# Causal masks added by VectorE instead of TensorE, issue lists of their own for every turn, padded transposes, and constants moved out of the head

## What was changed

It has four parts.

1. The matmul that added the mask in the three narrow units of each group is gone, with its constant. VectorE adds the mask there as in the wide units: one masked maximum for every head, two of 256 columns in each of two units and four of 128 in the third, in place of one reduction of 512 columns.
2. Every turn has lists of its own. They carry tasks of the element before past the turn's boundary (`-` before a task), and of two before (`--`). Turns were bound together before by lists that ended with their own work.
3. The transposes of the row maxima yield 80 rows where they yielded 48 and those of the coefficients 72 where they yielded 8; the rows added are zeros.
4. The picking matrix and a zeroed buffer, used in the tail alone, are made later by GpSimd (`pick0` to `pick3`).

```diff
+MAX_PLANES = 5
+COEF_WIDE = 72
 ORDER = {
+    "head": {
+        "pe": ("cond xt k q v gates"),
+        "dve": ("xs cond xn cols k q gates"),
...
-    "middle": {
-        "pe": ("s1.0.0 pv.0.1 s2.0.0 s2.0.1 s1.0.1 s2.0.2 pv.0.2 pv.0.3 s2.0.3 s2.0.4 s1.0.2 s1.0.3 s2.0.5 s2.0.6"
...
+    "turn1": {
+        "pe": ("xt -s2.3.0 -s1.3.6 -s2.3.1 -s1.3.7 -pv.3.1 -s1.3.8 -s2.3.2 -s1.3.9 -s2.3.3 -pv.3.2 -s1.3.10 -s2.3.4 "
+                 "-s2.3.5 s1.0.0 -pv.3.3 s1.0.1 -s2.3.6 -max.3 s1.0.2 -s2.3.7 -o.3 s1.0.3 -s2.3.8 s1.0.4 -s2.3.9 "
...
+        "dve": ("xs -s1.2.3 -s1.2.4 -s1.2.5 -s1.2.6 -s1.2.7 -s1.2.8 -s1.2.9 -s1.2.10 -s1.3.0 -s1.3.1 -s1.3.2 -s1.3.3 "
...
+TURNS = [("head", -1), ("first", 0), *((f"turn{b}", b) for b in range(1, B - 1)), ("final", B - 1), ("tail", B)]
+PROGRAM = {e: [turn_task(it, word) for plan, it in TURNS for word in ORDER[plan][e].split()] for e in ENGINES}
...
-        row_max = [sb(f"row_max{i}", [P, PARTS, GH, TT]) for i in range(2)]
+        row_max = [sb(f"row_max{i}", [P, MAX_PLANES, GH, TT]) for i in range(2)]
...
+            def tail_constants(part):
+
+                if part == 0:
+                    nc.gpsimd.memset(coef_parts[:, :, :], 0.0)
+                    nc.gpsimd.memset(pick[:, :, :, :], 0.0).then_inc(pick_step, 1)
+                else:
+                    pool.wait_ge(pick_step, part)
                     nc.gpsimd.affine_select(out=pick[:, :, :, :], in_=pick[:, :, :, :], compare_op=ALU.not_equal,
-                                            fill=1.0, base=-part * E, pattern=[[-2, FB], [0, DE], [-1, 2]],
-                                            channel_multiplier=1).then_inc(const_step, 1)
-                pool.wait_ge(const_step, 3 + PARTS)
+                                            fill=1.0, base=(1 - part) * E, pattern=[[-2, FB], [0, DE], [-1, 2]],
+                                            channel_multiplier=1).then_inc(pick_step, 1)
...
-                    if masked_by_max(a):
-                        if u == 0 and it == 0:
-                            dve.wait_ge(row_masked, 1)
-                        nc.vector.tensor_tensor_reduce(
-                            out=s1_bank[u % 2][:, 0:w], in0=s1_bank[u % 2][:, 0:w], in1=causal_row[:, T - w:T], scale=1.0,
+                    if u == 0 and it == 0:
+                        dve.wait_ge(row_masked, 1)
+                    for i in range(nh):
+                        scores = s1_bank[u % 2][:, w * i:w * (i + 1)]
+                        final = nc.vector.tensor_tensor_reduce(
+                            out=scores, in0=scores, in1=causal_row[:, T - w:T], scale=1.0,
                             scalar=MASKED, op0=ALU.add, op1=ALU.max,
-                            accum_out=row_max[s % 2][:, 0, h, qt].unsqueeze(1)).then_inc(s1_reduced, 1)
-                    else:
-                        nc.vector.reduce_max(row_max[s % 2][:, 0, h:h + nh, qt],
-                                             s1_bank[u % 2][:, 0:nh * w].rearrange("p (h k) -> p h k", h=nh),
-                                             AX_X).then_inc(s1_reduced, 1)
+                            accum_out=row_max[s % 2][:, 0, h + i, qt].unsqueeze(1))
+                    final.then_inc(s1_reduced, 1)
...
-                                                 k_stack[0:KROWS, h, 0:w], start=(i == 0), stop=masked_by_max(a))
-                    if not masked_by_max(a):
-                        diagonal = dst[:, 0:nh * w].rearrange("p (h k) -> p h k", h=nh)[:, :, w - P:w]
-                        final = nc.tensor.matmul(diagonal, ident_bf[:, :], causal[:, :].unsqueeze(1).to_broadcast([P, nh, P]),
-                                                 start=False, stop=True)
+                                                 k_stack[0:KROWS, h, 0:w], start=(i == 0), stop=(i == nh - 1))
...
-                    nc.tensor.transpose(misc_bf[0:PARTS * GH * TT, 0:P],
+                    nc.tensor.transpose(misc_bf[0:MAX_PLANES * GH * TT, 0:P],
...
-                        final = nc.tensor.transpose(misc[0:E, P * t:P * (t + 1)], coef[:, t, :], ident[:, :])
+                        final = nc.tensor.transpose(misc[0:COEF_WIDE, P * t:P * (t + 1)], coef[:, t, :], ident[:, :])
```

More of the change, by code:

```diff
@@ L80 @@
 ORDER = {
-    "first": {
[17 rows of a table removed]
-    },
-    "middle": {
[21 rows of a table removed]
+    "head": {
+        "pe": ("cond xt k q v gates"),
+        "dve": ("xs cond xn cols k q gates"),
+        "act": ("xt k q stack v"),
+        "pool": ("xs late"),
+        "sp": ("stack"),
+    },
+    "first": {
[10 rows of a table added]
+    },
[21 rows of a table added]
+    },
[22 rows of a table added]
+    },
[25 rows of a table added]
+    },
[25 rows of a table added]
+    },
[22 rows of a table added]
+    },
[31 rows of a table added]
     },
     "final": {
[19 rows of a table removed]
[21 rows of a table added]
     },
     "tail": {
[8 rows of a table removed]
-        "sp": ("xres -fin fin"),
[7 rows of a table added]
+        "sp": ("xres -max.3 -cl -fin fin"),
     },
@@ L168, in task, with turn_task @@
     return (int(parts[1]), parts[0], int(parts[2]) if len(parts) > 2 else 0)
-def slots(has_prev, has_cur, has_next, engine="pe"):
-    plan = "first" if not has_prev else "tail" if not has_cur else "middle" if has_next else "final"
-    return [task(word) for word in ORDER[plan][engine].split()]
-PROLOGUE = [(0, *numbered(name)) for name in (
-    "xin", "xs", "cond", "xn", "cols", "late", "xt", "k", "q", "stack", "v", "gates")]
-KINDS = {-1: PROLOGUE, 0: slots(False, True, True), **{b: slots(True, True, True) for b in range(1, B - 1)},
-         B - 1: slots(True, True, False), B: slots(True, False, False)}
-LOOP = (1, B - 1)
+def turn_task(it, word):
+    back = len(word) - len(word.lstrip("-"))
+    return (it - back, *task(word[back:]))
+TURNS = [("head", -1), ("first", 0), *((f"turn{b}", b) for b in range(1, B - 1)), ("final", B - 1), ("tail", B)]
+ENGINES = ("pe", "dve", "act", "pool", "sp")
+PROGRAM = {e: [turn_task(it, word) for plan, it in TURNS for word in ORDER[plan][e].split()] for e in ENGINES}
 FILL_TAIL = {("y", 0): 2, ("x2t", 0): 9, ("g", 0): 2}
 MISC_TASKS = ("o", "ot", "x2t", "lg", "ct", "xt", "q", "k", "v", "max")
-def misc_uses(kind):
-    return [x for x in KINDS[kind] if x[1] in MISC_TASKS and (kind, x[1]) not in ((-1, "k"), (-1, "v"))]
-def s_of(it, wanted):
-    return next(s for s, name, _ in KINDS[it if isinstance(it, int) else 1] if name == wanted)
+MISC_RANK = {x: n for n, x in enumerate(
+    x for x in PROGRAM["pe"] if x[2] in MISC_TASKS and (x[0], x[2]) not in ((-1, "k"), (-1, "v")))}
 def misc_at(it, use):
-    before = len(misc_uses(-1))
-    if isinstance(it, int) and it <= 0:
-        return (before if it == 0 else 0) + misc_uses(it).index(use)
-    before += len(misc_uses(0))
-    each = len(misc_uses(1))
-    if isinstance(it, int) and it >= LOOP[1]:
-        before += (LOOP[1] - 1) * each + (len(misc_uses(B - 1)) if it == B else 0)
-        return before + misc_uses(it).index(use)
-    return it * each + (before - each + misc_uses(1).index(use))
+    return MISC_RANK[(it, *use)]
 def wait_v(eng, b, misc_read, v_read):
@@ L216, in wait_v, with walk @@
     else:
-        eng.wait_ge(misc_read, misc_at(b - 1, (s_of(b - 1, "v"), "v", 0)) + 1)
-def turn_of(s, name, a):
-    return (B - 1, s, name[1:], a) if name[0] == "-" else (B, s, name, a)
+        eng.wait_ge(misc_read, misc_at(b - 1, (0, "v", 0)) + 1)
 def need(eng, sem, value):
-    if not isinstance(value, int) or value > 0:
+    if value > 0:
         eng.wait_ge(sem, value)
-def walk(eng, engine, run):
-    for task in PROLOGUE:
-        run(-1, *task)
-    for task in slots(False, True, True, engine):
-        run(0, *task)
-    for it in range(*LOOP):
-        for task in slots(True, True, True, engine):
-            run(it, *task)
-    for task in slots(True, True, False, engine):
-        run(B - 1, *task)
-    for task in slots(True, False, False, engine):
-        run(*turn_of(*task))
+def walk(engine, run):
+    for x in PROGRAM[engine]:
+        run(*x)
 def block_kernel(nc, x, Wq, bq, Wk, bk, Wv, bv, Wo, bo, gamma, beta, router, w_gate, w_up, w_down,
@@ L294, in block_kernel @@
         ident, ident_bf = sb("ident", [P, P]), sb("ident_bf", [P, P], BF16)
-        causal = sb("causal", [P, P], BF16)
         causal_row = sb("causal_row", [P, T])
@@ L322, in block_kernel @@
         lmax, esum, erec = (sb(x, [P, TT]) for x in ("lmax", "esum", "erec"))
-        logit, expo, rank, coef, coef_rest = (
-            sb(x, [P, TT, E]) for x in ("logit", "expo", "rank", "coef", "coef_rest"))
+        logit, expo, rank, coef_rest = (sb(x, [P, TT, E]) for x in ("logit", "expo", "rank", "coef_rest"))
+        coef = sb("coef", [P, TT, COEF_WIDE])
         prob = sb("prob", [P, TT, 2 * E])
@@ L345, in block_kernel @@
         ct_step = sem("ct_step")
+        pick_step = sem("pick_step")
         cond_mm = sem("cond_mm")
@@ L408, in first @@
         def first(it):
```

(77 more changed lines are left out.)

## What the kernel has to compute

```python
q, k, v = split_heads(x @ Wq + bq), split_heads(x @ Wk + bk), split_heads(x @ Wv + bv)
att = jnp.einsum('bhtd,bhsd->bhts', q, k) * (1.0 / math.sqrt(Dh))      # 8 x 16 x 512 x 512
att = jnp.where(causal[None, None], att, -jnp.inf)
att = jax.nn.softmax(att, axis=-1)
o = jnp.einsum('bhts,bhsd->bhtd', att, v)
...
topk_probs, topk_idx = jax.lax.top_k(router_probs, TOP_K)
coef = jnp.sum(jax.nn.one_hot(topk_idx, E, dtype=x.dtype) * topk_probs[..., None], axis=2)
expert_out = jnp.einsum('etd,edh->eth', jax.nn.silu(gate) * up, experts_down)
routed = jnp.einsum('eth,te->th', expert_out, coef)
```

## Where the time went without the edit

| | |
|---|---|
| time, median of 3 runs | 521.52 us (516.39 to 522.48) |
| span of the profiled execution | 517.1 us |
| mean granted TensorE clock | 0.960 |
| PE (TensorE matmul) busy | 468.1 us, 91% |
| DVE (VectorE) busy | 374.1 us, 72% |
| ACT (ScalarE) busy | 272.8 us, 53% |
| POOL (GpSimd) busy | 252.8 us, 49% |

### Its profile

The page is one execution under the profiler, slowest core; times in us unless marked ns, Lnnn a source line. Parts: engine busy times, 40 slices in busy tenths (PEclk is TensorE's granted clock), DMA queues, the critical chain, the costliest instruction groups (busy, mean ns, idle before and its releaser), DMA issues. The chain is left out here.

```text
span 517.1 us, 9099 instructions
## 1 busy us (share of the span) xinstructions
PE 468.1 (91%) x3122; PEld 239.6 (46%) x3122; DVE 374.1 (72%) x1046; ACT 272.8 (53%) x571; POOL 252.8 (49%) x344
## 2 busy tenths in 40 slices
PE   3478889999999999999999999999999998899897
PEld 2224334544644553545454453545454454344554
DVE  4687746997589748985699648985789757875165
ACT  2214554775558535765568435764567534755321
POOL 7534356533865077535764077525763251523530
PEclk9857996999999999999999999999999999999999
DMA  4674452332333234323443134323433222003000
GB/s 106 164 171 115 117 152 50 85 94 85 106 99 87 56 113 117 100 69 106 114 101 90 42 111 112 97 61 104 129 83 98 83 77 60 2 2 104 1 21 22
DMA packets 40942, 45.31 MB, mean 88 GB/s; under 512 B 9448, under 2 KB 32520, under 8 KB 40896
## 3 DMA queue, kind: packets, MB, share of 16 engines
q1 hardware_dynamic: 35652, 40.92, 29.9%
q10 hardware_dynamic: 5244, 3.82, 2.6%
HBM read 33.70 MB, written 10.61 MB: 86 GB/s over the span
## 5 line engine op out<-in xcount | busy, mean ns | idle before, releaser
L799 ACT ACTIVATE probs<-s_bank 128x512 f32<-128x512 f32 x320 | 179.9, 596 | 97.2 <-PE s_bank L1199 95.6
L979 DVE CUSTOM_DVE_ANT_0 s_bank<-s_bank,causal_row 128x512 f32<-128x512 f32 (+1 forms) x256 | 156.2, 642 | 28.9 <-PE s_bank L1179 27.3
L1179 PE MATMUL s_bank<-k_stack,q_stack 72*128 72x256 bf16 (+3 forms) x512 | 129.6, 314 | 10.7 <-DVE row_max L979 5.1
L1199 PE MATMUL s_bank<-q_stack,k_stack 75*128 75x128 bf16 (+3 forms) x512 | 120.4, 308 | 15.3 <-DMA q_stack<-max_rows 7.6
L662 POOL TENSOR_SCALAR_AFFINE_SELECT probs<-probs 128x512 f32<-128x512 f32 (+1 forms) x96 | 75.5, 794 | 116.2 <-ACT probs L799 116.0
L1199 PEld LDWEIGHTS s_bank<-q_stack,k_stack 75*128 75x128 bf16 x512 | 43.1, 100 | 92.0 <-ACT probs L799 41.1
L1218 PE MATMUL pv_bank<-probs,v_aug 128*32 128x512 f32 (+3 forms) x1024 | 83.2, 444 | 0.0
L1179 PEld LDWEIGHTS s_bank<-k_stack,q_stack 72*128 72x128 bf16 x512 | 47.3, 100 | 75.0 <-DVE row_max L979 38.5
L984 DVE TENSOR_REDUCE row_max<-s_bank 128x2 f32<-128x512 f32 (+1 forms) x96 | 64.5, 687 | 16.9 <-PE s_bank L1183 16.0
L1218 PEld LDWEIGHTS pv_bank<-probs,v_aug 128*32 128x32 f32 x1024 | 26.1, 110 | 43.8 <-issue 34.2
L1067 DVE SCALAR_TENSOR_TENSOR silu_sb<-tanh_sb,gate_bank 128x512 f32<-128x512 f32 x38 | 26.1, 687 | 21.6 <-ACT tanh_sb L852 21.3
(11 more groups left out here) (183 smaller groups left out, 546.0 us busy)
## 6 DMA issues: line engine op xcount, KB each, us to landing
k_stack<-k_scr SPq DMA_DIRECT2D x96, 96.0 KB
q_stack<-q_scr SPq DMA_DIRECT2D x93, 96.0 KB
coef_all<-coef_scr SPq DMA_DIRECT2D x28, 256.0 KB, 3.9
k_scr<-k_parts SPq DMA_DIRECT2D x32, 96.0 KB, 1.9
q_scr<-q_parts SPq DMA_DIRECT2D x31, 96.0 KB, 1.9
k_scr<-k_parts SPq DMA_DIRECT2D x32, 64.0 KB, 1.8
x_res<-in_L_attn_x SPq DMA_DIRECT2D x8, 256.0 KB, 3.7
x_in<-in_L_attn_x ACTq DMA_DIRECT2D x7, 256.0 KB, 2.8
```

What stands on the lines that cost most here:

```text
L799: nc.scalar.activation(dst, src, ACT.Exp, scale=SCALE).then_inc(exp_done, 1)
L979: nc.vector.tensor_tensor_reduce(out=s1_bank[u % 2][:, 0:w], in0=s1_bank[u % 2][:, 0:w], in1=causal_row[:, T - w:T], scale=1.0, scalar=MAS ...
L1179: final = nc.tensor.matmul(dst[:, w * i:w * (i + 1)], q_stack[0:KROWS, h, P * qt:P * (qt + 1)], k_stack[0:KROWS, h, 0:w], start=(i == 0), ...
L1199: final = nc.tensor.matmul(dst[:, at:at + w], k_stack[0:MROWS, hh, P * j:P * (j + 1)], q_stack[0:MROWS, hh, P * j:T], start=True, stop=True)
```

## Forecast, written ahead of the run

The prediction took TensorE as the bound in mid-kernel, nearly tied with VectorE after the change. From 521.5 us it took 7 for the turns and 4 for the ends: 510.5, say 510 us, range 496 to 524.

## On the chip

Change in run time: -6.4%.

| | before | after |
|---|---|---|
| time, median | 519.7 us (516.39 to 522.48) | 489.97 us (483.97 to 497.66) |
| ratio, with its 95% interval | | 0.936 (0.926 to 0.947) |
| span of the profiled execution | 517.1 us | 495.9 us |
| mean granted TensorE clock in it | 0.960 | 0.935 |
| PE, DVE, ACT, POOL busy | 468.1, 374.1, 272.8, 252.8 us | 446.8, 394.5, 268.0, 253.0 us |

The forecast was 510 us, 496 to 524. Two of the four executions after (491.39 and 497.66 us, the second of them the profiled one) had a lower clock than the others, and the ratio is taken without them; the two medians by themselves give 0.943.

What follows compares the result with a forecast made beforehand.

Steps and rivals of the forecast that it cites:

- Removing the mask matmuls gives back 14 us of TensorE's time, all of it where TensorE binds.: Mask matmuls in mid-kernel: removing them frees 14 us of TensorE, 1.8 us a turn, all where TensorE binds.
- VectorE gets 67 us more, and a turn can't go below 51 us.: Masked maxima on VectorE: 2.1 us more a group, 67 us in all, 8.3 a turn; a turn below 51 out of reach.
- A turn takes about 53.5 us and will take 52.5.: Steady turns: from about 53.5 to 52.5 us, giving back about 1 us in each of seven turns, 7 us.
- the tie with VectorE: In each turn after the change VectorE needs 50.4 us and TensorE 49.5, so the two nearly tie.
- The longer lists fill idle time at both ends, 4 us.: Both ends of the kernel: lists across turn boundaries fill some of TensorE's idle time; the ends are given 4 us.
- The picking matrix made later brings little.: Head of the kernel: VectorE is busy 16.5 of the second 20 us, so making the matrix later brings little.
- The padded transposes are worth nothing, perhaps 1 us.: Padded transposes stream as many columns as before: counted at nothing, perhaps 1 us of gain.
- Slower, if VectorE's work doesn't fit into its gaps: 54.5 us a turn, 528 us.: Rival: VectorE becomes the bound, a turn takes 54.5 us, the kernel about 528; slower by over 2% had chance 0.12.

## Review

### Why the prediction was wrong

The prediction had the right sign and about a third of the size: 510 us forecast, 490 us measured, a fall of 30 us for its 11. Two steps failed. It took a turn for 53.5 us, which averaged 55.7, and let VectorE's added work, taken for three times its size, nearly bind it, so that 1 us a turn was left to gain; 3.4 were gained. And it gave the lists 4 us at the two ends and nothing in the turns; alone they brought 13 us, nearly all of it in the turns.

The main cause of the gain is the new lists. They work in two ways: with masks and transposes as before, and only the constants made later beside them, they took the kernel from 519.0 to 505.7 us (ratio 0.979, 0.970 to 0.987); and they turn the move of the masks from a loss into a gain. Moving all masks to VectorE with the old lists made the kernel slower, 550.3 us (ratio 1.066, 1.057 to 1.075); with the new lists it took it from 505.7 to 494.6 us. The step from the old lists to the new is worth 2% with the masks on TensorE and 10% with them on VectorE (550.3 to 494.6 us). The right sign of the forecast is therefore in part luck: the edit that it counted on first would by itself have made the kernel 6.6% slower.

In the third turn, at full clock in all of them and measured from one output projection to the next, the parts add up: 57.0 us before, 55.2 with the lists, 53.5 with the masks on VectorE as well, 52.9 with the padding as well.

Point by point:

- **"Removing the mask matmuls gives back 14 us of TensorE's time, all of it where TensorE binds."** The price per matmul, 0.22 and 0.11 us from start to start, was read rightly. That it binds was argued from TensorE being the fullest engine, and it doesn't hold by itself: with the old lists the turn went from 57.0 to 61.6 us, and with three of four groups moved a turn at full clock was still 57.0. With the new lists it is worth 11 us by the medians. In the profiles the turns are 7 us shorter by it and the head 9, in which the clock fell at different times, so that the head's part is not shown to be the masks' own.
- **"VectorE gets 67 us more, and a turn can't go below 51 us."** This term was mis-sized by three. The accumulator's read of 0.14 us and the next maximum start at the same time, and a maximum starts before the end of the one ahead of it: from start to start 0.38 us for 256 columns and 0.25 for 128, where the sum of durations gave 0.58 and 0.45. The reduction that is saved counts 0.60 us in this way, not 0.69. VectorE's busy time rose from 374.1 to 394.5 us, 20 us, and with the masks alone moved it rose as much, to 394.4. The five steady turns of the kernel after took 52.4 us and more, but VectorE was idle for 4.6 us and more in each of them (busy 45.8 of 52.9 us in the third): it did not bind.
- **"A turn takes about 53.5 us and will take 52.5."** From one output projection to the next the seven turns average 55.7 us before and 52.3 after; a steady one at full clock is 57.0 and the third one 52.9. So the turn after came out near the forecast, and the one before had been taken 2 us too short, which left 1 us to gain where 3.4 were gained: 24 us in seven turns where 7 were forecast. This is the step that cost most. That 52.5 was nearly met is luck, as it came from the tie with VectorE above.
- **"The longer lists fill idle time at both ends, 4 us."** Mis-sized, and looked for in the wrong place. Half of their worth is in the last two turns, where TensorE was visibly idle: with the lists alone these fell from 103.2 to 95.2 us. The other half is in the five turns ahead of them (286.5 to 278.3 us), where TensorE is shown busy 96% of the time. There the third turn fell from 57.0 to 55.2 us and TensorE's busy time from 54.8 to 53.0 us for nearly the same work: waits between pipelined matmuls had been counted as busy. In the two score passes what exceeds the shortest distance from start to start fell from 4.2 to 1.6 us a turn. The head, up to the first output projection, took 96.7 us before and 96.0 after, but 89.0 in the profile without the padding, where a stretch at half clock was missing (the clock between 62 and 80 us was 0.87 before, 0.65 after and 1.00 there). So one profile of each kernel does not show what the head gained.
- **"The picking matrix made later brings little."** GpSimd's work in the first 20 us fell from 16.1 to 8.5 us, and the first output projection came at 96.0 us for 96.7 in the profiles. Nothing shows a gain from it, but the move was not timed alone: it is part of what is called the lists here.
- **"The padded transposes are worth nothing, perhaps 1 us."** Mis-sized. A transpose that yields 48 rows starts 0.31 us after a matmul of 512 columns that needs 0.22, and the next starts 0.17 us after it; with 80 rows these are 0.22 and 0.05 us. Four a turn, some of them beside matmuls that yield only 32 rows, where less is saved, make 0.6 us of the third turn (53.5 to 52.9), 0 to 0.8 in three others. The kernel took 494.6 us without the padding and 490.0 with it, on two occasions and with overlapping single times, so that the 4.6 us are a rough figure. The Trainium skill, "TensorEngine Tiling (Array Packing)", Key Properties, states that changing the tiling mode drains the TensorE. If a transpose of 48 rows is such a change, the trace agrees: about 0.1 us on each side of it and none at 80 rows. The transposes of 8 rows, of 32-bit numbers, show no such cost. No run here shows whether they are one.
- **"Slower, if VectorE's work doesn't fit into its gaps: 54.5 us a turn, 528 us."** This rival was the nearest to what the old lists did, and it named the right mechanism, bursts on VectorE and waits for a bank. It missed the second half, the clock.

That second half was shown by two runs. With all masks on VectorE and the old lists, VectorE was busy 3.57 of 3.6 us in one place of each turn, TensorE only 2.58 of 3.6 with idle times of 0.61 and 0.31 us that a row maximum ended, and then the granted clock was 0.50, 1.2 GHz, for 10.2 us, in every steady turn. With the masks of the third group, whose narrow units share that place with the layer norm's statistics, put back on TensorE the kernel took 528.6 us; with those of the first group put back instead it took 552.4. The same work on each engine, 24 us apart: the place decides. It is not the whole account: with the third group's masks back most turns still had some 3 us at half clock. The Trainium skill, "TensorE: Matmul & The Clock Gate", A second HAM failure mode: psum-queue depth-cycling, tells of a kernel whose short idle times between groups of matmuls made the clock go to and fro. The trace agrees: in the 3.6 us before the fall no idle time was longer than 0.61 us.

What the new lists do in that place can be read from them: the statistics stand ahead of unit 4 of the third group, in some turns just behind it, not between units 8 and 9, so that wide units lie between them and the narrow ones. In the kernel after, the stretch as far behind the output projection has VectorE busy 3.60 of 3.6 us and TensorE 3.33, at full clock. Which single move in the lists brings how much was not tried. What also stays open is why, with the old lists and three groups moved, a turn at full clock gained nothing although 1.3 us of matmuls were gone from it: the trace shows them turned into idle time (TensorE busy 53.6 of 57.0 us, 54.8 before), and not which step of the round holds the turn's length.

### What to carry to other kernels

Work that is moved between two engines that feed each other has to be judged together with the order around it: one edit cost 31 us with one order and gained 11 with another. To price an operation in a stream take the distance from start to start in the timeline, on VectorE as on TensorE, not the mean duration of its group; and take the length of a turn from two marks in the trace, of the same turn where every turn has its own lists. A TensorE that is shown 96% busy can still hide 2 us of waits in a turn of 57, so lists are worth another look before the work is called the bound.

### What the runs showed of the hardware that was not expected

- Short waits can cost more in clock than in time. About 1 us of idle time in a stretch of 3.6 us was followed by 10.2 us at half clock, which by an estimate (half of it) costs a full TensorE some 5 us: the turn grew from 57.0 to 61.6 us. In the kernel before an idle time of 0.57 us left the clock as it was.
- A transpose that yields 48 rows costs 0.2 us more than one of 80 rows between matmuls of the score passes (0.31 and 0.17 us from start to start for 0.22 and 0.05), and four transposes of 8 rows, of 32-bit numbers, cost no more than four of 72 (0.11 us each).
- The same instruction of VectorE, the normalisation of 128 columns, has a mean of 395 ns in the kernel before and 640 ns in the one after:

```profile
L1044 DVE TENSOR_SCALAR x_n<-x,mean_var_x,rstd_x 128x128 f32<-128x128 f32 x28 | 15.6, 640 | 0.0
```

  The run of the lists alone has 638 ns, the one with the masks alone 396, so it comes with the lists. In one place read in the trace GpSimd ran its own instructions at the same time (four took 2.70 us, for 1.11 in a turn of before). That the two get in each other's way was not tested. These instructions take 6 us more in all, but VectorE's busy time as a whole rose by only 1.2 us with the lists alone (374.1 to 375.3).
